# Interference halves that meet at one row tile, weights loaded in 2 KB rows, and a new order of splits ahead of the top layers

## The diff under test

Four edits in the last stage, and their counterparts in the layout of the inputs.

1. *The order of the units.* The first half now runs over tiles 1 to 7 and then 0, the second over tiles 0 to 7. Units 7 and 8 are therefore the same tile, and unit 8 loads no chunks. `by_chunk` and `by_state` get the number of loads to wait for as an argument, and SP's loop the new tile numbers; its store of unit 5 stands ahead of the loads for unit 9. The first chunks, loaded at the end of the output projection, are those of tile 1.
2. *Unit 8's order on PE.* States 0 and 1 by state, then states 2 and 3 by chunk.
3. *The second-half weights.* They lie in memory by k-half and no longer by matrix; each of the four DMAs a state writes two rows of 2 KB a partition. ACT reads the first pair of unit 7 ahead of the negations of states 0 and 1.
4. *The top layers.* ACT rounds z (a Copy behind each Gelu), so `split_z` is one subtract a tile; on DVE `hidden(0)` stands ahead of `normalise(1)`, and `hidden(1)` to `hidden(3)` ahead of `split_z(1)`.

```diff
@@ load_split
-        for m in range(2):
+        for kh in range(2):
             for x in range(2):
-                eng.dma_start(self.parts[x][:, n, :, 1 + m, :].bitcast(F32),
-                              later[LATER_INT + 2 * n + m, :, x * SPLIT_WIDTH:(x + 1) * SPLIT_WIDTH]
-                              .rearrange("p (k e) -> p k e", k=DK)).then_inc(self.state_loaded[n], 16)
+                eng.dma_start(self.parts[x][:, n, KH * kh:KH * (kh + 1), 1:3, :]
+                              .rearrange("p k m e -> p k (m e)").bitcast(F32),
+                              later[LATER_INT + 2 * n + kh, :, x * SPLIT_WIDTH:(x + 1) * SPLIT_WIDTH]
+                              .rearrange("p (k e) -> p k e", k=KH)).then_inc(self.state_loaded[n], 16)
...
@@ SP
-            for tile in range(1, BEHIND):
-                load_a(tile, tile)
-            with sp.Fori(BEHIND, ROW_TILES) as tile:
-                load_a(tile, tile)
-                store(tile - BEHIND, tile - BEHIND, 0)
-            for tile in range(BEHIND):
+            for u in range(1, BEHIND):
+                load_a(u, u + 1)
+            with sp.Fori(BEHIND, TURN) as u:
+                load_a(u, u + 1)
+                store(u - BEHIND, u - BEHIND + 1, 0)
+            load_a(TURN, 0)
+            store(TURN - BEHIND, TURN - BEHIND + 1, 0)
+            store(TURN + 1 - BEHIND, TURN + 1 - BEHIND + 1, 0)
+            for tile in range(1, BEHIND):
                 load_a(tile + ROW_TILES, tile)
-                store(tile + ROW_TILES - BEHIND, tile + ROW_TILES - BEHIND, 0)
+                store(tile + ROW_TILES - BEHIND, (tile + ROW_TILES - BEHIND + 1) % ROW_TILES, 0)
...
@@ PE
-            by_state(TURN, 1)
-            by_state(TURN + 1, 0, half_begins=True)
-            by_chunk(TURN + 2, 1)
+            by_state(TURN, 1, TURN + 1)
+            by_state(TURN + 1, 0, TURN + 1, half_begins=True, states=range(2))
+            by_chunk(TURN + 1, 0, TURN + 1, states=range(2, N))
+            by_chunk(TURN + 2, 1, TURN + 2)
...
@@ ACT
-            for n in range(2):
-                int_w.negate(act, n)
-            iteration(TURN - 1, TURN, 0, states=range(2, N))
+            strengths(TURN, 0, 1)
+            for pair in range(2):
+                read(TURN, 1, pairs=range(pair, pair + 1))
+                if pair == 1:
+                    roots(TURN)
+                for n in range(2 * pair, 2 * pair + 2):
+                    int_w.negate(act, n)
+            weigh_pairs(TURN - 1, 0)
+            mark_zeros(TURN)
...
@@ ACT, gelu
+                    act.wait_ge(gelu_done, DK * h + et + 1)
+                    act.activation(z_t[h][0][:, et, :], y[:, et, rows(h)], ACT.Copy).then_inc(z_rounded, 1)
@@ DVE, split_z
-                    dve.wait_ge(gelu_done, DK * h + et + 1)
-                    step(dve.tensor_copy(z_t[h][0][:, et, :], y[:, et, rows(h)]))
+                    dve.wait_ge(z_rounded, DK * h + et + 1)
@@ DVE
             sum_squares(1)
+            hidden(0)
             normalise(1)
-            hidden(0)
-            hidden(1)
+            for n in range(1, DK):
+                hidden(n)
             split_z(1)
-            hidden(2)
-            hidden(3)
```

More of the change, by code:

```diff
@@ L1198 @@
     CHUNKS = 4
+    FIRST_TILE = 1
     def __init__(self, ctx, nc, links):
@@ L1474, in interference_and_top_phase @@
         gelu_done = sem("t_gelu_done")
+        z_rounded = sem("z_rounded")
         z_split = sem("z_split")
@@ L1671, in chunk_of_state, with by_chunk @@
                 return last
-            def by_chunk(u, j):
+            def by_chunk(u, j, loads, states=range(N)):
                 pe.wait_ge(ri_out, 2 * u + 2)
                 for x in range(CHUNKS):
-                    pe.wait_ge(a_loaded[x], 16 * (u + 1))
-                    for n in range(N):
+                    pe.wait_ge(a_loaded[x], 16 * loads)
+                    for n in states:
+                        if len(states) < N and x == 0:
+                            pe.wait_ge(int_w.state_ready, n + 1)
                         last = chunk_of_state(u, j, x, n)
@@ L1683, in by_chunk, with by_state @@
                             last.then_inc(chunk_used, 1)
-            def by_state(u, j, half_begins=False, states=range(N)):
+            def by_state(u, j, loads, half_begins=False, states=range(N)):
                 pe.wait_ge(ri_out, 2 * u + 2)
@@ L1728, in _ @@
             pe.wait_ge(tiny_set, 7)
-            by_state(LAST, 1, states=range(2))
+            by_state(LAST, 1, LAST, states=range(2))
             turn(2)
             turn(3)
-            by_state(LAST, 1, states=range(2, N))
+            by_state(LAST, 1, LAST, states=range(2, N))
             turn(0)
@@ L1888, in weigh_pairs, with iteration @@
                 last.then_inc(terms_done, 1)
-            def iteration(u, next_tile, j, states=()):
+            def iteration(u, next_tile, j):
                 strengths(u + 1, next_tile, 1 - j)
@@ L1893, in iteration @@
                 roots(u + 1)
-                for n in states:
-                    int_w.negate(act, n)
                 weigh_pairs(u, j)
                 mark_zeros(u + 1)
-            strengths(0, 0, 0)
+            strengths(0, finish.FIRST_TILE, 0)
             read(0, 0)
@@ L1903, in _ @@
             with act.Fori(0, TURN // 2) as i:
-                iteration(2 * i, 2 * i + 1, 0)
-                iteration(2 * i + 1, 2 * i + 2, 1)
-            for n in range(2):
-                int_w.negate(act, n)
-            iteration(TURN - 1, TURN, 0, states=range(2, N))
+                iteration(2 * i, 2 * i + 2, 0)
+                iteration(2 * i + 1, 2 * i + 3, 1)
+            strengths(TURN, 0, 1)
[7 more added lines that the diff above has]
+            mark_zeros(TURN)
             iteration(TURN, 0, 1)
```

16 lines of the change are left out of this document (8 added, 8 removed).

## The program it belongs to

```python
attn_r = out_r @ Wo_r.T + bo_r
attn_i = out_i @ Wo_i.T + bo_i
R = einsum('bnd,ned->bne', attn_r, int_Wr) - einsum('bnd,ned->bne', attn_i, int_Wi)
I = einsum('bnd,ned->bne', attn_r, int_Wi) + einsum('bnd,ned->bne', attn_i, int_Wr)
phase = arctan2(Ii * Rj - Ri * Ij, Ri * Rj + Ii * Ij)      # for each pair of states i, j
f = cos(phase) * strength
sup_r = einsum('bijd,bjd->bd', f, R); sup_i = einsum('bijd,bjd->bd', f, I)
# sup is normalised per row
mr = sup_r @ meas_Mr.T - sup_i @ meas_Mi.T
mi = sup_r @ meas_Mi.T + sup_i @ meas_Mr.T
amp = sqrt(mr ** 2 + mi ** 2)
z = gelu(layernorm(amp @ post_W.T + post_b) * post_g + post_be)
h = relu(concat([z, r_x]) @ W_top1 + b_top1)
h = relu(h @ W_top2 + b_top2)
y = h @ W_top3
```

## Where the time went without the edit

| what | us |
|---|---|
| median of 3 runs | 2890.45 (2889.97 to 2892.84) |
| the profiled execution's own time | 2891.73 |
| its span in the profile | 2889.9 |
| PE busy | 2830.2 (98%) |
| DVE busy | 1166.6 (40%) |
| ACT busy | 934.0 (32%) |
| POOL busy | 903.7 (31%) |
| interference units, first to last matmul (line 1665) | 2340.3 to 2713.3 |
| last store of the result is issued | 2888.25 |

### Profiler output for the unedited kernel

One profiled execution on the slowest core, in us unless ns is written; L12 is line 12 of the kernel. 1 busy time (PEld: TensorE's weight loads), 2 busy tenths in 40 slices (PEclk: granted clock), 3 DMA queues, 4 the chain that ended last, 5 costly groups with the idle time before them and its releaser, 6 DMA issues. The chain is left out here.

```text
span 2889.9 us, 37953 instructions
## 1 busy us (share of the span) xinstructions
PE 2830.2 (98%) x14414; PEld 2317.4 (80%) x14414; DVE 1166.6 (40%) x1212; ACT 934.0 (32%) x1273; POOL 903.7 (31%) x634
## 2 busy tenths in 40 slices
PE   8999999999999999999999999999999999899898
PEld 6888887888888888888877888888878878778776
DVE  4233246642332300311112233333335629888944
ACT  2000001110022111221115666555553225555743
POOL 5555545665454644555534000000003100100000
PEclk9999999999999999999999999999999999999999
DMA  5222224432254432577753111111049965766411
GB/s 194 69 76 73 69 73 164 149 125 71 69 198 150 165 131 101 176 275 294 300 207 123 58 58 58 58 58 58 29 126 327 303 247 200 258 221 226 152 55 66
DMA packets 161791, 419.90 MB, mean 145 GB/s; under 512 B 16193, under 2 KB 53953, under 8 KB 145218
## 3 DMA queue, kind: packets, MB, share of 16 engines
q1 hardware_dynamic: 132946, 284.78, 30.1%
q10 hardware_dynamic: 24304, 121.65, 10.4%
q0 software_dynamic: 4480, 12.65, 1.3%
HBM read 277.46 MB, written 141.56 MB: 145 GB/s over the span
## 5 line engine op out<-in xcount | busy, mean ns | idle before, releaser
L432 PE MATMUL ps<-mov_hi,w_hi 128*128 128x512 f32 x2176 | 675.0, 391 | 17.5 <-DVE mov_lo L600 11.5
L432 PE MATMUL ps<-mov_lo,w_hi 128*128 128x512 f32 x2176 | 672.3, 390 | 0.0
L432 PE MATMUL ps<-mov_hi,w_lo 128*128 128x512 f32 x2176 | 672.0, 390 | 0.0
L408 POOL TENSOR_TENSOR w_hi<-w_stage,zeros 128x512 fp32r<-128x512 f32 x272 | 390.8, 1437 | 654.6 <-PE ps L432 495.9
L432 PEld LDWEIGHTS ps<-mov_hi,w_hi 128*128 128x128 f32 x2176 | 409.0, 188 | 107.4 <-issue 12.0
L432 PEld LDWEIGHTS ps<-mov_lo,w_hi 128*128 128x128 f32 x2176 | 409.8, 188 | 85.6
L432 PEld LDWEIGHTS ps<-mov_hi,w_lo 128*128 128x128 f32 x2176 | 409.9, 188 | 85.5
L411 POOL TENSOR_TENSOR w_lo<-w_stage,w_hi 128x512 fp32r<-128x512 f32 x272 | 428.3, 1575 | 21.3
L486 ACT ACTIVATE out_sb<-ps,bias_cols 128x1024 f32<-128x1024 f32 x68 | 76.0, 1118 | 1048.3 <-PE ps L432 1048.2
L1665 PE MATMUL ri_banks<-int_hi,a_parts 128*128 128x512 f32 x1024 | 322.8, 395 | 13.6 <-DMA a_parts<-attn_scratch 5.4
L1665 PEld LDWEIGHTS ri_banks<-int_hi,a_parts 128*128 128x128 f32 x1024 | 195.4, 191 | 58.4 <-issue 10.1
(11 more groups left out here) (198 smaller groups left out, 3497.3 us busy)
## 6 DMA issues: line engine op xcount, KB each, us to landing
w_stage<-in_w_enc SPq DMA_DIRECT2D x272, 256.0 KB, 2.8
a_parts<-attn_scratch SPq DMA_DIRECT2D x64, 1024.0 KB, 4.8
u_scratch<-out_sb ACTq DMA_DIRECT2D x68, 512.0 KB, 2.6
later_scratch<-later ACTq DMA_DIRECT2D x33, 1024.0 KB, 9.5
attn_scratch<-attn_sb ACTq DMA_DIRECT2D x32, 1024.0 KB, 7.3
load_sb<-in_later SPq DMA_DIRECT2D x33, 512.0 KB, 8.6
load_sb<-u_scratch SPq DMA_DIRECT2D x32, 512.0 KB, 5.3
h_scratch<-load_sb ACTq DMA_DIRECT2D x32, 512.0 KB, 5.0
```

Source lines behind the costliest of these rows:

```text
L408: pool.tensor_tensor(w[0][:, q, :], w_stage[:, q, :], zeros[:], ALU.add) \
L432: last = pe.matmul(ps[:, j, half * HALF:(half + 1) * HALF], w[wp][:, q, kk * P:(kk + 1) * P], mov[mp][:, k, half * HALF:(half + 1) * HALF] ...
```

## Expected

TensorE, busy 98% of the span, was taken as the bound, with time lost at the half turn and in top2(0). Gains of 13.35 + 7.8 = 21.15 us from 2890.45 gave 2869.3 us, range 2866 to 2877.

## Timing with the edit

Faster: a run takes 0.69% less time than it did.

| what | before | after |
|---|---|---|
| median of the runs, us | 2891.64 (2889.97 to 2897.46, 4 runs) | 2872.77 (2867.89 to 2878.10, 4 runs) |
| the profiled execution's own time | 2891.73 | 2878.10 |
| its span | 2889.9 | 2876.3 |

The ratio is 0.9931, with a 95% interval of 0.9918 to 0.9945: faster by 18.9 us, or 0.7%, where 21.15 us were forecast. Against the forecast time of 2869.3 the median is 3.5 us longer, and 2.0 longer when the changed kernel was run again (2871.29). Note that the profiled execution of the changed kernel is the slowest of its four runs. Profile against profile only 13.6 us are gained, so the part of the difference that the change did not make has to be found as well.

What follows compares the result with a forecast made beforehand.

Steps and rivals of the forecast that it cites:

- The turn, what is removed: Between units 7 and 8: without unit 8's loads the gap, chunk waits and half clock go, up to 14.85 us.
- The wait for state 3's weights: Inside unit 8: a new TensorE wait for state 3's second-half weights, taken as 1.5 us.
- part 1: The half turn of the interference stage: 14.85 us removed less a new wait of 1.5, a gain of 13.35 us.
- the lower bound: Unit 8's new wait: state 3 lands 9.17 us after first issue, as state 0 did, so no wait.
- The upper bound: Unit 8's new wait: all 8.65 MB at 325 GB/s plus 2.72 us, so a wait of 3.2 us.
- ScalarE's order: Units 7 and 8: reading unit 7 ahead of the negations costs nothing; state 0 ready 2.2 us early, state 2 0.9.
- VectorE's delay behind the turn: After the turn: VectorE reaches unit 8's magnitudes some 3 us late and is level by unit 12.
- The top: Top layers, second half: top1(1) begins earlier because top2(0) waits only 0.2 us; a gain of 7.8 us.
- The first: At the turn: a wait of 11 us for state 3's weights plus 2.6 of clock, 2881.5 us; chance 0.08.
- The second: At the turn: rearranged rows run at half of 325 GB/s, a wait of 30 us, 2900 us; chance 0.03.
- The third: Top layers: nothing gained, as hidden(3) or ACT's Copy pairs come as late as the splits did; 2877.1 us, chance 0.05.
- the fourth: Behind 2662: TensorE's waits for ACT and DVE shrink as well, giving below 2866 us; chance 0.04.

Runs made afterwards that it cites:

- e4_state3_later: Changed kernel with unit 8's last half reordered so that state 3 is wanted after 66 matmuls, not 54; 2869.09 us, ratio 0.9909.
- e9_changed_again: The changed kernel run once more without an edit; 2871.29 us, ratio 0.9932 to the kernel before.
- e11_state3_from_sp: Changed kernel with state 3's four weight transfers issued by SP in its own queue instead of by GpSimd; 2871.88 us, ratio 0.9936.
- e3_unit8_by_state: Changed kernel with unit 8 taken wholly by state, as before the change; 2873.36 us, ratio 0.9931.
- e1_turn_only: Changed kernel with the top layers of before (casts on VectorE, old order); 2881.14 us, ratio 0.9959.
- e5_rows_1kb: Changed kernel with second-half weights in the old layout, four 1 KB rows a partition per DMA instead of two of 2 KB; 2870.37 us, ratio 0.9916.
- e8_copy_only: Changed kernel with VectorE's old order in the top layers, only the roundings of z moved to ScalarE; 2877.90 us, ratio 0.9946.

## Looking back

### Why the prediction was right, and where a step was off

**The turn, what is removed.** Held. No gap between units 7 and 8, no chunk wait in unit 8, the gap ahead of unit 7's fourth chunk stays (1.52 before, 1.14 after), none ahead of unit 9. `e4_state3_later`, which has no new wait, gains 190.14 - 175.11 = 15.0 us of the 14.85. That it comes so close is in part luck: against the old turn's other trace (187.88) it is 12.8 us, since the prediction took what one execution lost at half clock for the turn's own.

**The wait for state 3's weights.** This is the step that failed: a term too small, by its place and cause rightly named. Forecast 1.5 us and no fall of the clock; the profiled execution has 2.66 and 1.73, so part 1 is 10.5 and not 13.35. It begins unit 9 26.2 us behind unit 8's start, where 24 to 25 was the sign of being right. In three other traces the wait is what was forecast, 1.5 to 1.7 us with the clock left alone, and the stretch gains 12.9 to 13.1. The term should have been a range with two forms, since waits of its likely size were met by the clock in both ways.

What was wrong in it is the lower bound. 9.17 us is the time of state 0, which found its queue empty; state 3 stands behind state 2 on engines that are 95% busy, and no trace has it under 10.87 us. The upper bound carried all four states in one sum from state 0's first issue, 2.72 + 26.6 = 29.3 us, and this is nearly what came: 28.70 in the changed kernel's profile, 27.84 in `e9_changed_again`. Taking a value near the middle of the two gave a landing 11.3 us behind the issue, and it is 12.39. The argument that rows of 2 KB "can only help" had nothing behind it, as the packets are the same. The prediction's own sign of error, "over 12 us from issue to landing", is what the profile shows. The estimate by the page of the Trainium skill, 6.8 us a state and no wait, is met by no trace here: state 3 takes 10.87 us or more in all.

**ScalarE's order.** Held. State 0 was ready 2.0 us before unit 8 (2516.28 and two activations of 1.0 us: 2518.3, against 2520.3), 2.2 were forecast. State 2 was ready at 2530.1 against 2531.1, a margin of 1.0 us for 0.9. Its limit was the transfer [0.96 <-DMA] and not the roots; in `e9_changed_again` it followed the roots without a pause.

**VectorE's delay behind the turn.** Held, and it passed sooner. VectorE reached the magnitudes of unit 8 late and without idle time. One unit on, it waited for ScalarE again, and two units on, by as much as in the earlier trace rows (timeline):

```profile
2549.43 1.22 DVE L2107 TENSOR_TENSOR mag<-ri_squares 128x1024 f32<-128x1024 f32 x1
...
2570.36 1.23 DVE L2107 TENSOR_TENSOR mag<-ri_squares 128x1024 f32<-128x1024 f32 x1 [0.28 <-ACT ri_squares L1866]
...
2592.12 1.23 DVE L2107 TENSOR_TENSOR mag<-ri_squares 128x1024 f32<-128x1024 f32 x1 [0.94 <-ACT ri_squares L1866]
```

**The top.** Held: 7.9 us for 7.8. The reckoning had the fourth quarter 0.2 us late, and it is 0.15. ScalarE's four pairs end at 2850.9, ahead of the subtracts at 2852.32. The prediction did not say which of the two edits carries the sum; the runs say the order.

**The rest.** Of the profiled execution's shortfall against the sum (13.6 for 21.15) the turn makes 2.9. The other pieces, +1.46, +2.45 and +0.99, make up the rest, and each is within what executions of the same instructions differ by. The first interference product starts anywhere from 2337.82 (`e11_state3_from_sp`) to 2343.56 (`e3_unit8_by_state`) in programs that are alike up to there. The second piece comes and goes whatever the kernel (below). The last holds the Copies and splits of half 0, which the change does alter, but it is 154.3 us in one execution of the changed kernel and 153.2 in the other, 153.34 before, and 152.6 in `e1_turn_only`. These differences are in the medians only in part, whose 18.9 and 20.3 us (the second time) stand between.

**The rivals.** The first, a wait that eats most of the gain, holds in kind, with 4.4 us for its 13.6. The second, half the rate with longer rows, did not come: the queue ran at 355 GB/s from 2512 to 2530, and `e5_rows_1kb` has 12.30 us against 12.39. The third and the fourth did not show. Two figures beside the rivals do not follow from the prediction's own terms: with the 2.6 us of clock that it counts, its second rival makes the kernel slower from a wait of 20 us on and not 22.7, and its chances for faster than 2884.7 add up to some 0.97 and not 0.94.

### What to carry to other kernels

When a gap is filled by removing loads, ask what is wanted next and when it lands, counted over all that stands ahead of it in its queue; its time on an empty queue (9.17 us here) is no bound when the queue is full (10.87 to 12.99). The new wait took 4.4 of 14.9 us in one execution and 1.8 in another, and an order that asks for that operand 12 matmuls later takes it back in the trace. Where a new wait may or may not bring the clock down, forecast both forms. Order on a shared engine was worth more here than the work taken off it: seven of eight us in the top layers came from letting the results that TensorE wanted next pass those that it wanted later.

### What the runs showed that had not been expected

**The same idle time, two clocks.** Every program here idles 3.4 to 4.1 us just ahead of the interference stage. In the kernel before, in `e3_unit8_by_state` and in `e8_copy_only` the clock is at 2.4 GHz right behind it, and unit 7's fourth chunk is reached in 157.9 to 158.2 us; in ten others, two executions of the changed kernel among them, it falls there, and the chunk is reached in 159.5 to 160.7. The gaps are 3.45 to 3.49 us in the first three and 3.43 to 4.10 in the others, so their length does not tell the two apart. The window of 20 us that holds the stage's start shows the clock. Before:

```profile
2336.00:2356.00 20.00, 16.52 (x73) 13.37 (x72) 1.41 (x2) 1.59 (x4) 0.78 (x7) 1.00 0.62 243
```

After:

```profile
2336.00:2356.00 20.00, 16.39 (x60) 13.03 (x59) 1.41 (x2) 1.58 (x4) 0.78 (x7) 0.83 0.53 220
```

Between these two that is 2.4 us that no edit made, nearly as much as the 2.9 us by which the prediction missed the turn. What decides it was not found.

**A transfer's tail.** The last 2 us of state 3's landing in the changed kernel's profile move almost nothing (20 to 41 GB/s of 389), because one of sixteen engines is behind. In `e9_changed_again` the tail is there and shorter, 1.2 us, from the eighteenth to the twenty-third slice of 0.2 us, where the changed kernel's profile has 1.8 (GB/s from 2526 on):

```profile
GB/s 430 410 471 348 471 430 389 410 430 471 348 451 389 287 287 225 102 82 41 41 20 20 20 0 0 0 0 0 0 0 0 41 0 0 0 0 0 0 0 0
```

That is part of why the same program waits 2.50 us in one execution and 1.63 in another.
